# Feed-forward work moved ahead of attention, weights given transposed, in a four-stage transformer-layer kernel

**Profile.** One profiled execution on the slowest core, in us unless ns is written; L12 is line 12 of the kernel. 1 busy time (PEld: TensorE's weight loads), 2 busy tenths in 40 slices (PEclk: granted clock), 3 DMA queues, 4 the chain that ended last, 5 costly groups with the idle time before them and its releaser, 6 DMA issues. The chain is left out here.

```text
span 3615.7 us, 54576 instructions
## 1 busy us (share of the span) xinstructions
PE 3524.2 (97%) x20584; PEld 2506.3 (69%) x20584; DVE 2101.8 (58%) x4033; ACT 1367.8 (38%) x2592; POOL 2093.0 (58%) x804
## 2 busy tenths in 40 slices
PE   8999999799999999999999999999986999999999
PEld 6888888455555555555555555555536999999999
DVE  4444444677777777777777777777733222222222
ACT  2111111246566656556655565566552000000000
POOL 1222211369999999999999999999980111111110
PEclk9999999789999999999999999999997999999999
DMA  4333333412202211220221122022005222222221
GB/s 149 104 101 101 109 107 92 95 36 65 59 20 65 71 34 44 65 65 13 69 67 42 37 65 65 24 60 65 19 16 161 88 70 93 70 93 70 86 76 53
DMA packets 275845, 251.86 MB, mean 70 GB/s; under 512 B 58184, under 2 KB 212296, under 8 KB 275536
## 3 DMA queue, kind: packets, MB, share of 16 engines
q1 hardware_dynamic: 267344, 248.94, 24.0%
q10 hardware_dynamic: 8320, 0.52, 0.2%
HBM read 151.88 MB, written 96.47 MB: 69 GB/s over the span
## 5 line engine op out<-in xcount | busy, mean ns | idle before, releaser
L856 POOL TENSOR_TENSOR p_probs<-p_probs 128x2048 f32<-128x2048 f32 (+3 forms) x474 | 1753.4, 3708 | 175.9 <-PE p_o L975 84.0
L1032 DVE TENSOR_REDUCE p_mx<-p_sm 128x1 f32<-128x512 f32 (+3 forms) x2240 | 1387.6, 668 | 395.6 <-PE p_sm L934 242.3
L888 ACT ACTIVATE p_probs<-p_st 128x512 f32<-128x512 f32 (+1 forms) x2240 | 1161.9, 588 | 678.0 <-PE p_sum L975 274.4
L934 PE MATMUL p_sm<-p_k_st,p_q_st 96*128 96x512 f32 x1536 | 603.1, 419 | 4.1 <-DVE p_mx L1032 1.4
L958 PE MATMUL p_st<-p_q_st,p_k_st 98*128 98x512 f32 x1536 | 602.5, 430 | 3.0 <-ACT p_probs L888 2.4
L975 PE MATMUL p_o<-p_probs,p_v_st 128*32 128x512 f32 (+3 forms) x5120 | 572.9, 537 | 0.0
L1211 POOL TENSOR_TENSOR p_res<-p_x,p_bias 128x1024 f32<-128x1024 f32 x32 | 76.7, 2397 | 748.3 <-DMA out_dram<-p_res 700.3
L958 PEld LDWEIGHTS p_st<-p_q_st,p_k_st 98*128 98x128 f32 x1536 | 284.3, 191 | 281.4 <-ACT p_probs L888 207.4
L934 PEld LDWEIGHTS p_sm<-p_k_st,p_q_st 96*128 96x128 f32 x1536 | 288.2, 192 | 153.0 <-DVE p_mx L1032 84.2
L220 POOL TENSOR_TENSOR p_rot<-p_by_cos,p_by_sin 128x1280 f32<-128x1280 f32 x32 | 94.7, 2961 | 482.2 <-DVE p_by_sin L363 482.2
L93 PE MATMUL p_qkv<-p_w_hi,p_xt_hi 128*128 128x512 f32 x768 | 309.4, 403 | 2.5 <-DVE p_xt_lo L349 2.5
(11 more groups left out here) (125 smaller groups left out, 4053.4 us busy)
## 6 DMA issues: line engine op xcount, KB each, us to landing
p_q_st<-q_halves SPq DMA_DIRECT2D x192, 256.0 KB, 4.5
p_x<-in_L_attn_hidden_states SPq DMA_DIRECT2D x64, 512.0 KB, 4.5
q_halves<-p_f_hi SPq DMA_DIRECT2D x32, 512.0 KB, 3.3
q_halves<-p_f_lo SPq DMA_DIRECT2D x32, 512.0 KB, 4.1
o_halves<-p_o_hi SPq DMA_DIRECT2D x64, 256.0 KB, 2.2
o_halves<-p_o_lo SPq DMA_DIRECT2D x64, 256.0 KB, 2.1
p_o_hi<-o_halves SPq DMA_DIRECT2D x32, 512.0 KB, 4.2
p_o_lo<-o_halves SPq DMA_DIRECT2D x32, 512.0 KB, 5.3
```

What stands on the lines that cost most here:

```text
L856: pool.tensor_tensor(total, total, probs[:, t % NP, :, q0:BANK], ALU.add).then_inc(add_ok, 1)
L888: act.activation(out, src, ACT.Exp, scale=SM_SCALE).then_inc(p_ok, 1)
L934: mm = pe.matmul(sm[:, at, :], queries(h0), k_st[u][0:MROW, x * BANK:(x + 1) * BANK], start=True, stop=True)
L1032: dve.tensor_reduce(out, src, AX.X, ALU.max).then_inc(piece_used, 1)
```

**Starting point.**

| what | us |
|---|---|
| median of 3 runs (lowest, highest) | 3612.61 (3610.9, 3614.25) |
| profiled execution, its span | 3617.44, 3615.7 |
| TensorE busy over the span | 3524.2 (97%) |
| first q, k, v product starts | 33.3 |
| last product of the first stage ends, first of attention starts | 640.3, 656.96 |
| last product of attention ends | 2706.5 |
| first product of the third stage starts | 2770.0 |

**Task.**

```python
xn = layernorm(x)                                   # over 1024, eps 1e-5
q, k, v = xn @ Wq.T, xn @ Wk.T, xn @ Wv.T            # 32 query heads, 8 key/value heads of 32
q, k = rope(q), rope(k)
attn = softmax(where(causal, q @ k.T / sqrt(32), min))
a = (attn @ v) @ Wo.T                               # Wo 1024 x 1024
logits = xn @ W_router.T                            # 8 experts
w = one_hot(top2(softmax(logits))) * normalised_p    # summed over the two
h = einsum('td,erd->ter', xn, lora_A)               # rank 16
lora = einsum('ter,eor,te->to', h, lora_B, w) * 2.0
return x + a + (xn @ W_base.T + b_base) + lora
```

**Modification.** It makes four stages. The host passes q, k, v, base, adapter, router and Wo weights already transposed, and the two halves are made straight from the loaded rows; the first tile's products take the weights slice by slice as they come. The first stage also stores the transposed halves of x. A new second stage loads them and computes x + bias + base product + adapters into a scratch array, with the adapter products of a tile after the next tile's first products. Attention comes third, and the Wo product alone, with the scratch array added, last. A shared buffer is filled with the base weights at the end of the first stage's weight loads, and with Wo during attention. In attention the splitting of the output moves from GpSimd to ScalarE and VectorE, in place in PSUM, and three rules of Plan are changed. The diff, cut:

```diff
-def project_qkv(nc, x, wq, wk, wv, rope, ident_d, q_s, k_s, v_s):
+def project_qkv(nc, x, wqkv, wb, rope, ident_d, early, wb_in, q_s, k_s, v_s, xt_s):
...
-        NAT = 4
+        STAGED = KT * WBW // QKVW
         ident = s.sb("ident", [P, P], F32)
-        w_nat = s.sb("w_nat", [P, NAT, HID], F32)
+        w_nat = early[:].rearrange("p k c -> p (k c)")[:, 0:STAGED * QKVW].rearrange("p (n c) -> p n c", c=QKVW)
...
+            load(0, 0)
+            for k in range(KT):
+                if k >= STAGED:
+                    sp.wait_ge(w_lo_ok, k - STAGED + 1)
+                sp.dma_start(w_nat[:, k % STAGED, :], wqkv[k * P:(k + 1) * P, :]).then_inc(w_in[k], 16)
+                if k == 2:
+                    load(1, 1)
             sp.dma_start(rope_t[:], rope).then_inc(rope_in, 16)
-            load(1, 1)
+            sp.wait_ge(w_lo_ok, KT)
+            for k in range(KT):
+                sp.dma_start(early[:, k, :], wb[k * P:(k + 1) * P, :]).then_inc(wb_in[k], 16)
...
+                for half, t, ready in ((0, xt_hi, xh_ok), (1, xt_lo, xl_ok)):
+                    wait_alone(sp, ready, n + 1, waited)
+                    sp.dma_start(xt_s[half, toks, :], t[:, u].rearrange("p k c -> p (k c)").bitcast(F32)
+                                 ).then_inc(xt_out[u], 16)
...
-            for n, (_, _, col) in enumerate(weights):
-                act.wait_ge(w_tp, n + 1)
-                act.activation(w_hi[:, :, col:col + P], w_ps[n % WPS].rearrange("p (k c) -> p k c", k=KT),
-                               ACT.Copy).then_inc(w_hi_ok, 1)
...
+            def upper_weights(k):
+                act.wait_ge(w_in[k], 16)
+                act.activation(w_hi[:, k, :], w_nat[:, k % STAGED, :], ACT.Copy).then_inc(w_hi_ok, 1)
...
-            for n in range(NW):
-                pe.wait_ge(w_in[n % NAT], 16 * (n // NAT + 1))
-                if n >= WPS:
-                    pe.wait_ge(w_hi_ok, n - WPS + 1)
-                    pe.wait_ge(w_lo_ok, n - WPS + 1)
-                for k in range(KT):
-                    mm = pe.transpose(w_ps[n % WPS][:, k * P:(k + 1) * P], w_nat[:, n % NAT, k * P:(k + 1) * P], ident[:])
-                mm.then_inc(w_tp, 1)
...
+            def first_products():
+                pe.wait_ge(xh_ok, 1)
+                pe.wait_ge(xl_ok, 1)
+                for k in range(KT):
+                    pe.wait_ge(w_hi_ok, k + 1)
+                    pe.wait_ge(w_lo_ok, k + 1)
+                    for c in range(BANKS):
+                        cols = slice(c * BANK, (c + 1) * BANK)
+                        mm = three_passes(pe, qkv[:, cols], xt_hi[:, 0, k, :], xt_lo[:, 0, k, :],
+                                          w_hi[:, k, cols], w_lo[:, k, cols], k == 0, k == KT - 1)
+                        if k == KT - 1:
+                            mm.then_inc(mm_ok, 1)
...
+            def lower_weights(k):
+                dve.wait_ge(w_hi_ok, k + 1)
+                dve.tensor_tensor(w_lo[:, k, :], w_nat[:, k % STAGED, :], w_hi[:, k, :].bitcast(F32),
+                                  ALU.subtract).then_inc(w_lo_ok, 1)
...
+            full = fed["max"] >= 2 and fed["logits"] == RING
             go_on = self.mode == "values" and all(fed[k] for k in feed)
             if full or go_on or not feed:
                 return "value"
-        return min(feed, key=lambda k: (fed[k], k == "max")) if feed else None
+        return min(feed, key=fed.get) if feed else None
...
+                self.post("dve", ("norm", g, c), 2350, [("value", g, e), ("take", g, c)])
+                self.post("act", ("upper", g, c), 600, [("norm", g, c)])
+                self.post("dve", ("lower", g, c), 690, [("upper", g, c)])
+                self.post("sp", ("store", g, c), 760, [("lower", g, c)])
...
+                    if g == 3 and c == CH - 1:
+                        for k in range(KT):
+                            sp.dma_start(early[:, k, 0:HID], wo[k * P:(k + 1) * P, :]).then_inc(wo_in[k], 16)
...
-            def halves(g, c):
-                n = CH * g + c
-                wait_alone(pool, norm_ok, n + 1, waited)
-                wait_after_start(pool, o_out[c % 2], 32 * (CH // 2 * g + c // 2))
-                pool.tensor_copy(o_hi[:, c % 2, :], o_n[:, c % 2, :]).then_inc(oh_ok, 1)
-                pool.wait_ge(oh_ok, n + 1)
-                pool.tensor_tensor(o_lo[:, c % 2, :], o_n[:, c % 2, :], o_hi[:, c % 2, :].bitcast(F32),
-                                   ALU.subtract).then_inc(ol_ok, 1)
...
+            def upper(g, c):
+                n = CH * g + c
+                act.wait_ge(norm_ok, n + 1)
+                wait_after_start(act, o_out[c % 2], 32 * (CH // 2 * g + c // 2))
+                act.activation(o_hi[:, c % 2, :], sum_ps[:], ACT.Copy).then_inc(oh_ok, 1)
...
-                    wait_after_start(pe, norm_ok, CH * g + c)
+                    wait_after_start(pe, ol_ok, CH * g + c)
...
+                dve.tensor_tensor(sum_ps[:], o_raw[:, c % 2, :], sum_ps[:], ALU.mult).then_inc(norm_ok, 1)
+            def lower(g, c):
+                dve.wait_ge(oh_ok, CH * g + c + 1)
+                dve.tensor_tensor(o_lo[:, c % 2, :], sum_ps[:], o_hi[:, c % 2, :].bitcast(F32),
+                                  ALU.subtract).then_inc(ol_ok, 1)
...
+def feed_forward(nc, x, bias, lora_b, ident_d, iota_d, early, wb_in, xt_s, r_s):
...
+            def load_xt(n, u):
+                if not before(n, 2):
+                    wait_alone(sp, acc_ok, n - 1, waited)
+                for half, t in ((0, xt_hi), (1, xt_lo)):
+                    sp.dma_start(t[:, u].rearrange("p k c -> p (k c)").bitcast(F32),
+                                 xt_s[half, bass.ds(n * P, P), :]).then_inc(xt_in[u], 16)
+            def load_x(n, u):
+                if not before(n, 2):
+                    wait_alone(sp, res_ok, n - 1, waited)
+                sp.dma_start(x_t[:, u, :], x[bass.ds(n * P, P), :]).then_inc(x_in[u], 16)
+            def store(n, u):
+                wait_alone(sp, out_ok, n + 1, waited)
+                sp.dma_start(r_s[bass.ds(n * P, P), :], res[:, u, :]).then_inc(out_in[u], 16)
...
+            load_xt(0, 0)
             sp.dma_start(ident[:], ident_d).then_inc(consts_in, 16)
             sp.dma_start(iota[:], iota_d).then_inc(consts_in, 16)
             sp.dma_start(bias_t[:], bias.partition_broadcast(P)).then_inc(consts_in, 16)
+            load_x(0, 0)
+            load_xt(1, 1)
+            sp.dma_start(b_f[:], lora_b).then_inc(consts_in, 16)
+            load_x(1, 1)
+            by_pairs(sp, TILES - 2, lambda n, u: (load_x(n + 2, u), load_xt(n + 2, u), store(n, u)))
...
+                act.wait_ge(wb_in[k], 16)
+                act.activation(wb_hi[:, k, :], early[:, k, :], ACT.Copy).then_inc(w_hi_ok, 1)
+            act.wait_ge(consts_in, 64)
+            act.activation(b_hi[:], b_f[:], ACT.Copy).then_inc(w_hi_ok, 1)
...
+            pe.wait_ge(consts_in, 64)
+            def base_pass(u, b, k):
+                return three_passes(pe, acc[:, u, b, 0:widths[b]], xt_hi[:, u, k, :], xt_lo[:, u, k, :],
+                                    wb_hi[:, k, starts[b]:starts[b] + widths[b]],
+                                    wb_lo[:, k, starts[b]:starts[b] + widths[b]], k == 0, b == 0 and k == KT - 1)
+            def base_products(u, b):
                 for k in range(KT):
+                    mm = base_pass(u, b, k)
+                return mm
+            def first_products():
                 for k in range(KT):
+                    pe.wait_ge(w_hi_ok, k + 1)
+                    pe.wait_ge(w_lo_ok, k + 1)
+                    for b in (2, 1, 0):
+                        mm = base_pass(0, b, k)
+                mm.then_inc(ar_ok, 1)
+            def adapters(n, u):
                 pe.wait_ge(hgt_ok, n + 1)
                 pe.wait_ge(hgl_ok, n + 1)
+                pe.wait_ge(ar_left, n + 1)
+                if before(n, 1):
+                    pe.wait_ge(w_hi_ok, KT + 1)
+                    pe.wait_ge(w_lo_ok, KT + 1)
                 for b, cols in enumerate(columns):
                     mm = three_passes(pe, acc[:, u, b, 0:cols.stop - cols.start], hgt_hi[:], hgt_lo[:],
+                                      b_hi[:, cols], b_lo[:, cols], b == 0, True)
                 mm.then_inc(acc_ok, 1)
+            def turn_gates(n):
+                pe.wait_ge(hg_ok, n + 1)
+                pe.transpose(tp[:], hg[:], ident[:]).then_inc(ht_ok, 1)
+            def tile(n, u):
+                pe.wait_ge(xt_in[u], 16 * (n - u) + 32)
+                if before(n, 1):
+                    first_products()
+                else:
+                    if not before(n, 2):
+                        pe.wait_ge(out_ok, n - 1)
+                    base_products(u, 0).then_inc(ar_ok, 1)
+                    base_products(u, 1)
+                    adapters(n - 1, 1 - u)
+                    base_products(u, 2)
+                    turn_gates(n)
+                if before(n, 1):
+                    turn_gates(0)
```

(272 more changed lines are left out.)

143 lines of the change are left out of this document (23 added, 120 removed).

**Predicted.** TensorE was taken to bound all stages; the sum is what leaves its stream and its boundary stops. Terms 28 + 45 + 5 + 20 - 27 - 25 = 46 us gained, 3612.6 to 3567 us; range 3515 to 3605.

**After the run.** Change in run time: +0.66%.

The changed kernel takes 3638.44 us (median of 4 runs, 3633.71 to 3641.6), the one before 3613.32 us; the ratio is 1.0066, with a 95% interval of 1.0053 to 1.0079. The change made the kernel slower by 25 us; the forecast was 46 us faster.

A forecast was written before the change was run, and what follows sets the result against it.

The forecast's parts named there:

- The stop for the halves: Second stage: halves of x are requested about 4.3 us before wanted, loads land after 5 to 6 us; 0.8 us a tile, 25 us lost.
- Attention: Attention stage: without the halves on GpSimd and with changed order, TensorE loses less to switching and filling; 1.2 us a group, 20 us gained.
- The eight transposes of x: Last stage's tiles: eight transposes of x, 0.87 us a tile, vanish from the second and fourth stage; 32 tiles, 28 us gained.
- Boundary behind attention: From the last attention product until the halves of x are ready: 63.5 us shrink to 18 with Wo in place; 45 us gained.
- Start: Kernel start: first tile paced by the loads, base weights queued ahead of the third tile of x; 5 us gained, net.
- New boundary: Between first and second stage: TensorE waits nearly 25 us for draining and about 3.6 MB, then some half clock; 27 us lost.
- The way to slower that was named in advance: Second stage stops 2.5 us a tile (55 us more), attention order costs 1.5 us a group (44 more): some 3666 us; slower 0.08.

**Why the prediction was wrong.**

The kernel was forecast at 3567 us and took 3638, 25 us more than before where 46 less was forecast. The main cause is a request made too late: in the new feed-forward stage the transposed halves of x for tile n+2 were asked for only when the adapter products of tile n had ended, in the middle of tile n+1, though no adapter product reads them. TensorE stopped 30 times for 58.0 us in all, and lost about 27 us more behind the stops, 18 of them at the lower clock. With the request tied to the gate transpose, behind the last product that reads the buffer, and nothing else changed, the kernel took 3557.8 us, 81 us less and 1.5% under the kernel before.

- **The stop for the halves, priced at 25 us: the step that failed.** The forecast named the mechanism (requested 4.3 us before they are wanted; measured 4.1) and mis-sized it. Its price was 0.8 us a tile, as if one load of 5 to 6 us had to land; the trace shows 1.93 us (58.0 over 30), because a tile needs two loads: the second is issued 0.53 us behind the first and lands 5.4 us later, and the product starts 6.0 and 6.5 us after the first request in the two stops that were looked at. What a stop costs beyond its length was left out: the lower clock behind 12 of the 30 stops (18 us) and a lost overlap of 0.24 us a stop (7 us). 85 us came, not 25, which is 60 us of error.
- **Attention, forecast to gain 20 us, lost 15: a wrong sign, 35 us of error.** The forecast took from GpSimd's load, busy 114 of 121 us, that without the splitting and with the new order TensorE would lose less to switching and filling. GpSimd's work in attention fell (from 1866.6 to 1753.3 us), but TensorE had hardly waited for it: its waits inside attention were 10.8 us before, and this is the one row on GpSimd among them:

```profile
PE p_sum L975 <- POOL p_probs L856: 1.5, 1, 1.5
```

  TensorE's own stream is what bounds the stage, and it got an order with 572 runs of value products (those with 32 columns of weights) where it had 527. From the kernel with the early request, putting back only the rule that lets a value product in took the time from 3557.8 to 3539.9 us and attention from 2067.2 to 2052.1; putting only the splitting back on GpSimd (545 runs) gave 3548.0 and 2059.1. With the whole attention stage as before it was 3544.2 and 2053.0. So the new rule is what cost the time; that it did so through the number of runs is likely, not shown. Nor did moving the splitting make attention faster: with 531 runs and the splitting on the other two engines it is as long as with the old stage. TensorE waited 6 us less in it (6.6 against 12.6), and its stream took 5 us more.
- **The eight transposes of x, 28 us: right, but hidden.** The second and fourth stage without the stops take 464.3 + 350.8 us where the old last stage took 841.1: 26 us less.
- **Boundary behind attention, 45 us: 6 too small.** From 63.6 to 12.5 us between attention and the next product, 51 us. The first products behind it run at the lower clock in both kernels.
- **Start, 5 us: too small.** 15.4 us. The first product starts at 13.1 us, not 33.3. Of these 20 us a new stop of 2.4 us in front of the second tile's products, with the lower clock behind it, takes a part back. The wait for the third tile of x behind the base weights, which was subtracted, did not come: no stop on x stands in the trace there.
- **New boundary, 27 us: nearly right.** A stop of 21.4 us and about 2 us at the lower clock. The stop before attention shrank from 16.6 to 12.8 us, which was not counted.

The two large errors, 60 and 35 us, add up to more than the 71 us between forecast and result; the start and the boundaries, each better than forecast, hid some 25 us of them. The way to slower that was named in advance (longer stops for the halves and an attention order that costs) is the one that came; it was given too little weight.

The Trainium skill (DMA: Bandwidth & Descriptors, Anatomy of one DMA) gives a fixed part of about 2 us for a transfer of any size, on GpSimd's path. These transfers go by SyncE's queue, and the trace has only their whole time, 4.1 and 5.4 us for 512 KB each from issue to landing, so no run here shows a fixed part.

The Trainium skill (TensorE: Matmul & The Clock Gate, What's actually happening) says that the lower clock is the default and activity lifts it. The trace agrees where the lower clock came: behind 12 of the 30 stops products start 0.33 us apart, and 0.18 us apart some 3 us later.

**What to carry to other kernels.**

Release a buffer at its last reader, not at the end of the tile: when work is moved so that a tile's end slides into the next tile, every wait that stood on that end must be read again, since a double buffer needs its request one full landing time before use. Price a short stop of TensorE with what comes behind it, the lower clock and the lost overlap, here about half as much again (58 and 27 us). Before relieving a busy side engine, look for a wait on it in TensorE's list. If there is next to none, as here (1.5 us on GpSimd in attention), relief has next to nothing to give, and an order that is changed with it can cost more.

**What the runs showed of the hardware.**

Stops of only 1.80 to 2.34 us, behind 12 us and more of dense products, were followed in 12 of 30 cases by about 3 us of products 0.33 us apart where 0.18 is the full clock's, a loss of 1.5 us each. Behind the other 18, one of them of 2.48 us, the products came 0.18 us apart at once. Without the stops the granted clock of the window 800 to 900 us was 1.00, with them 0.95. Leaving the products with 128 columns of weights for those with 32 and coming back cost TensorE about 0.24 us a time (0.27 at the place shown), and orders of the same products with 572 and with 531 such excursions took 2067.2 and 2052.1 us.
